# Four layers of convolution on one core: strips, a square root and stores of the last two layers in another order

### What does this kernel compute?

```python
def reference(x, ...):
    x = x + _L0_conv_ref(_gn(x), ...)   # a 3x3 convolution, a position-dependent 3x3 filter, another 3x3
    x = x + _L1_conv_ref(_gn(x), ...)   # Hartley transform, 32x32 modes mixed, back, with a refinement
    x = x + _L2_conv_ref(_gn(x), L2_conv_alpha, L2_conv_beta, L2_conv_kernels)
    x = x + _L3_conv_ref(_gn(x), L3_conv_K)
    return x

def _gn(v, G=32, eps=1e-5):
    ...
    m = jnp.mean(g, axis=(2, 3, 4), keepdims=True)
    s = jnp.var(g, axis=(2, 3, 4), keepdims=True)
    return ((g - m) / jnp.sqrt(s + eps)).reshape(v.shape)

def _L2_conv_ref(x, alpha, beta, kernels):
    ...
    k = jnp.einsum('a,ahw->hw', alpha[:8], kernels)
    out = _depthwise3x3(x, k)
    return out + x * beta[0] + _highpass(x) * alpha[8]

def _L3_conv_ref(X, K):
    ...
    out = lax.conv_general_dilated(Xr, K, window_strides=(STRIDE, STRIDE), padding=[(PAD, PAD), (PAD, PAD)], ...)  # 9x9, one kernel for all channels
```

### What does the change do?

`MID` falls from 15 to 12, so strips 12, 13 and 14 follow layer 2's convolution, on TensorE and on VectorE. Before TensorE's sum for the statistics of layer 2 stand three strips of the rest instead of two. ScalarE prepares group 3 of layer 3 before the square root of layer 2 and not behind it. SyncE issues stores and loads of groups behind other strips; the store of group 2 moves from strip 18 to strip 1 of the next step, and for the last image behind all strips.

```diff
--- before.py
+++ after.py
@@ -1448,7 +1448,7 @@
     FIRST = NI - LAG
     NW = len(STRIPS)
     UNITS = GROUPS * NW
-    MID = 15
+    MID = 12
     QP = QUADS + 2
     with ExitStack() as ctx:
         def sb(name, shape, dt=F32):
@@ -1617,20 +1617,22 @@
                         if u + NW < UNITS:
                             to_strip(b - 1, u + NW)
                         from_strip(b - 1, u)
-                        if u == 5 and b > 1:
+                        if u == 1 and b > 1:
+                            store(b - 2, 2)
+                        if u == 6 and b > 1:
                             replace(b - 2, 2)
                             store(b - 2, 3)
-                        if u == 11:
+                        if u == MID - 1:
                             if b > 1:
                                 replace(b - 2, 3)
                             store(b - 1, 0)
-                        if u == MID:
+                        if u == MID + 1:
                             replace(b - 1, 0)
                             store(b - 1, 1)
                         if u == 18:
                             replace(b - 1, 1)
-                            store(b - 1, 2)
                 if b == B:
+                    store(b - 1, 2)
                     store(b - 1, 3)
 
             straight_steps(body)
@@ -1688,11 +1690,10 @@
                     act.activation(B3[:, :, :, :].rearrange("p a k m -> p (a k) m").rearrange("p k (o f) -> p k o f", f=PHASES),
                                    B3R.rearrange("p a k m -> p (a k) m").rearrange("p k (f o) -> p k o f", f=PHASES),
                                    ACT.Copy).then_inc(b_hi, 1)
-                if here:
-                    std(2, b)
                 if before:
                     by_phase(b - 1, 1 - s, 3, ALL)
                 if here:
+                    std(2, b)
                     act.wait_ge(scale_done[2], b + 1)
                     for q in range(NT):
                         normalised(b, s, q)
@@ -1814,11 +1815,11 @@
                     if here and n + 2 < NI:
                         columns(b, n + 2)
                 if before:
-                    convolve3(b - 1, range(FIRST, FIRST + 2))
+                    convolve3(b - 1, range(FIRST, FIRST + 3))
                 if here:
                     sums(2, b)
                 if before:
-                    convolve3(b - 1, range(FIRST + 2, MID))
+                    convolve3(b - 1, range(FIRST + 3, MID))
                 if here:
                     if not before:
                         pe.wait_ge(b_lo, 1)
```

### Where does the old version spend its time?

One profiled execution on the slowest core, in us unless ns is written; L12 is line 12 of the kernel. 1 busy time (PEld: TensorE's weight loads), 2 busy tenths in 40 slices (PEclk: granted clock), 3 DMA queues, 4 the chain that ended last, 5 costly groups with the idle time before them and its releaser, 6 DMA issues. The chain is left out here.

```text
span 3871.4 us, 75188 instructions
## 1 busy us (share of the span) xinstructions
PE 3235.5 (84%) x23384; PEld 2438.6 (63%) x23384; DVE 2850.5 (74%) x4717; ACT 1414.8 (37%) x2349; POOL 2362.2 (61%) x1289
## 2 busy tenths in 40 slices
PE   0089999999999999999997765777638889888896
PEld 0068888888888888888885665555625555445552
DVE  4579999999999999999996654767546546555561
ACT  0043333333333333333331221667124444434442
POOL 0068988998988889898986000444034555555553
PEclk9999999999999999999999777989769999999998
DMA  9623333333333333333333698634843565765647
GB/s 223 149 73 97 89 97 92 93 94 91 98 90 97 90 95 94 92 97 91 98 90 84 254 204 184 152 100 119 145 135 82 130 161 124 192 147 142 162 105 188
DMA packets 600138, 478.12 MB, mean 124 GB/s; under 512 B 104657, under 2 KB 516113, under 8 KB 595089
## 3 DMA queue, kind: packets, MB, share of 16 engines
q1 hardware_dynamic: 596864, 472.57, 49.5%
q10 hardware_dynamic: 3088, 2.90, 0.3%
HBM read 258.28 MB, written 71.30 MB: 85 GB/s over the span
## 5 line engine op out<-in xcount | busy, mean ns | idle before, releaser
L415 POOL TENSOR_TENSOR c_pr<-c_pr 128x1024 f32<-128x1024 f32 x384 | 962.4, 2506 | 31.4 <-DVE c_pr L586 11.8
L586 DVE SCALAR_TENSOR_TENSOR c_pr<-c_p,b3p,c_x0o 128x512 f32<-128x512 f32 x640 | 475.4, 745 | 78.8 <-PE c_p L544 69.2
L1788 PE MATMUL s_pc<-s_gw,s_b 128*128 128x512 f32 x960 | 455.2, 625 | 74.2 <-DMA s_gw<-s_g 61.2
L595 DVE SCALAR_TENSOR_TENSOR c_py<-c_x0o,c_w,c_py 128x512 f32<-128x512 f32 x640 | 476.3, 744 | 25.2 <-ACT c_py L461 24.9
L544 PE MATMUL c_p<-c_yh,w_hi 128*128 128x512 f32 x1152 | 456.5, 396 | 9.1 <-DVE c_pr L586 7.9
L544 PE MATMUL c_p<-c_yl,w_hi 128*128 128x512 f32 x1152 | 455.3, 395 | 0.0
L544 PE MATMUL c_p<-c_yh,w_lo 128*128 128x512 f32 x1152 | 454.4, 394 | 0.0
L1288 POOL TENSOR_TENSOR r_out<-r_x,r_out 128x1024 f32<-128x1024 f32 x64 | 154.1, 2408 | 476.2 <-DVE r_out L1357 476.1
L441 POOL TENSOR_TENSOR c_xl<-c_x,c_xh 128x650 fp32r<-128x650 f32 x128 | 217.7, 1701 | 270.8 <-ACT c_xh L494 270.8
L1788 PEld LDWEIGHTS s_pc<-s_gw,s_b 128*128 128x128 f32 x960 | 184.7, 199 | 307.0 <-issue 239.1
L470 ACT ACTIVATE c_th<-c_to 128x650 fp32r (+1 forms) x128 | 95.9, 749 | 650.4 <-PE c_pf L513 576.7
(11 more groups left out here) (221 smaller groups left out, 6995.3 us busy)
## 6 DMA issues: line engine op xcount, KB each, us to landing
s_gw<-s_g SPq DMA_DIRECT2D x160, 272.0 KB, 5.5
c_x<-in_x_rows_dram SPq DMA_DIRECT2D x256, 160.0 KB, 3.2
c_x0o<-c_x0e SPq DMA_DIRECT2D x256, 130.0 KB, 2.4
st_x<-in_x_dram SPq DMA_DIRECT2D x64, 512.0 KB, 15.6
c_to<-c_te SPq DMA_DIRECT2D x256, 128.0 KB, 2.5
c_xr<-in_x_dram SPq DMA_DIRECT2D x256, 128.0 KB, 2.8
x<-c_out SPq DMA_DIRECT2D x256, 128.0 KB, 2.5
a_x<-x SPq DMA_DIRECT2D x64, 512.0 KB, 7.4
```

The source lines that it names most:

```text
L415: pool.tensor_tensor(PR[:, 2 * k:2 * k + 2, :], PR[:, 2 * k - 2:2 * k, :], PR[:, 2 * k:2 * k + 2, :], ALU.add).then_inc(add_done, 1)
L586: dve.scalar_tensor_tensor(rows(PR[:, k, :] if k < 8 else PL[:, m.s, :]), rows(p3[k % 3][:, :]), t.b3p[:, bass.ds(m.b, 1), k], shifted(m, ...
L595: dve.scalar_tensor_tensor(y, shifted(d, k), w1[:, k:k + 1], y, ALU.mult, ALU.add)\
L1788: ins = pe.matmul(pC[u % 3][:, :], B3[:, kind, quad, :], GW[:, strip_of(u)[1], :, quad:quad + QUADS], start=(quad == 0), stop=(quad == 2))
```

### How long did it take before?

| | before |
|---|---|
| time, median of 3 runs | 3876.09 us (3872.45 to 3878.28) |
| profiled execution | 3873.3 us, span 3871.4 us |
| TensorE matmul / weight load, busy | 3235.5 us (84%) / 2438.6 us (63%) |
| VectorE / ScalarE / GpSimd, busy | 2850.5 (74%) / 1414.8 (37%) / 2362.2 us (61%) |
| mean granted clock of TensorE | 0.947 |

### What was predicted before the run?

TensorE was taken to bound each image of layers 2 and 3. Per image -8.8 + 1.6 - 2.2 + 1 = -8.4 us, in seven images -59 us, gave 3817 us, 8 in 10 between 3795 and 3852.

### Faster or slower?

About level: a run takes 0.36% less time than it did.

The changed kernel takes 3865.74 us (median of 7 runs, 3853.49 to 3868.21) against 3876.09 us before (7 runs, 3869.38 to 3882.99): a ratio of 0.9964, with a 95% interval of 0.9950 to 0.9978. It is faster by some 10 us, where 59 were forecast; 3865.74 lies above the stated range of 3795 to 3852. The profiled execution spans 3854.9 us.

What follows compares the result with a forecast made beforehand.

Steps and rivals of the forecast that it cites:

- Three strips leave the path in front of the convolution: Between layer 2's sum and its convolution: three strips remain instead of seven, start 12.2 us after the sum, 8.8 us saved.
- a wait of 3.86 us for VectorE to free a PSUM buffer: Behind layer 2's sum: PSUM buffers come free about 3.2 us after it, plus 0.6, before the three strips' 8.4 us.
- ScalarE's group of layer 3 in the idle time before the square root: Before layer 2's normalisation: the 4.99 us group fits into 15.31 us of idling, readying layer 2's first tile some 5 us earlier.
- three strips more behind layer 3's sum would fill the 8 us: Behind layer 3's sum: 8.3 us of strips enter the stretch holding 8.04 us of waiting; next first strip only 1.6 us later.
- the slow strip: Next image's first strip, 4.99 us after its wait for a window: it loses its extra 2.2 us.
- the window of the last strip: Strip 19's window, behind two loads and two stores in SyncE's queue: 1 us an image taken back.
- The last image: Counted among the seven images in which both layers run, each forecast to save 8.4 us.
- The other side: Loads and stores ahead of strip 19's window hold it and SyncE up 10 us more an image: 3887 us; slower: 0.06.

### Why was the prediction wrong?

The main cause of the small gain: what three strips fewer give in front of layer 2's convolution, 5.9 us an image, is lost again behind it, because the moved strips did not, as forecast, fill the wait for the next image's first window. DMA work made that wait, the strips brought more of it, and the wait stayed, now in front of the last strip. The time from layer 3's sum to the next image's first strip grew from 26.8 to 32.4 us. With 2 MB of loads and stores moved out of that stretch, into the convolution, and nothing else altered, no strip waited for a window, the stretch fell to 26.6 us and the changed kernel from 3866 to 3824 us. But the kernel before, with the same 2 MB moved, took 3826 us, with a stretch of 20.5 us: there the change gives 6.0 us an image in front and costs 6.1 behind, since no wait is left to fill. So neither with those transfers in the stretch nor without them do the moved strips bring much, and the 59 us were not to be had from them.

Point by point:

- **Three strips leave the path in front of the convolution: right, but sized too large.** The forecast was 8.8 us an image (some 21 us less 12.2), measured are 5.9 (20.0 to 14.1 us). One part is that a single image was read, at 21.0 us, where the seven average 20.0. The other is mostly that the three strips take 9.93 us and not 8.4: they start 4.35 us behind the sum, after a wait of 3.86 us for VectorE to free a PSUM buffer (3.8 us were forecast), and the first of them runs at a granted clock of 0.53, near 1.2 GHz.

- **ScalarE's group of layer 3 in the idle time before the square root: it fits there, and pays nothing.** With the old order put back into the changed kernel it took 3863 us against 3866.

- **The step that failed: three strips more behind layer 3's sum would fill the 8 us in which TensorE waited for the next image's first window, "while the windows have arrived".** The forecast for all behind the sum was 0.4 us more (1.6 of strips, 2.2 less for the slow strip, 1 for the window of the last strip, strip 19), measured are 3.7 (5.6 more up to the first strip, 1.9 less from there to layer 2's sum). The wait was not room but the time of the transfers ahead of that window: the DMA engines were 0.93 busy over 22.8 us there. The moved strips bring their own windows and results into the same stretch. In one image DMA work rose from 0.93 x 22.8 = 21.2 to 0.88 x 28.3 = 24.9 us: windows 3.3 us more, results 3.1, loads 0.8, and 3.5 less for a store of 1 MB that had left. The wait came back at strip 19 (4.49 us), and with it a slow strip (4.27 us where 2.84 is usual); the forecast had taken the slow strip out and put none back.

- **The last image was counted like the other six.** It has no convolution behind it that could gain, and its stretch grew by 5.3 us (21.2 to 26.5) although TensorE had waited 11.54 us in it. The next strips' windows stand in SyncE's queue behind the result of strip 19, which three strips more make later: the first of them is now issued at 3770.12 us, 21.1 us behind the sum (before, at 3786.88, 15.4 us behind it).

- **The other side was named rightly, loads and stores ahead of strip 19's window, and priced as a small term of 1 us.** Only its cause was too narrow: with those loads and the store issued one strip later, behind that window, strip 19 started on time, the next image's first strip waited 6.71 us, and the kernel took 3873 us. In this trial the amount of work due in the stretch counted, and not its order.

- **What made the change faster at all** is SyncE's new order. With the strips moved but the stores and loads behind the same strips as before, the kernel took 3888 us, slower than before by 0.26% (0.15 to 0.37%). The new order takes the store of group 2 out of the stretch and issues the loads and the store behind strip 13 instead of strip 15; no run parts the two.

By the measured stretches the sum is -5.9 x 7 + 3.7 x 6 + 5.3 = -13.8 us, of the same size as the 10 us between the medians and the 16.5 between the two profiled executions that the stretches are read from.

Why was there room in the convolution? SyncE's queue is in program order and stood at the window of strip 17, whose place comes free only when TensorE has done strip 12, behind the convolution; so the next load was issued only then, and over 25 us the DMA engines were 0.06 busy. SyncE's waits in the changed kernel, 3112 to 3400 us (us in total, times, longest), have this stand as their longest, 25.0 us:

```profile
SPq L272 <- PE s_pc L1789: 82.1, 9, 25.0
```

The Trainium skill's page "DMA: Bandwidth & Descriptors" (section "Anatomy of one DMA — SWDGE (gpsimd) path") says that the DMA engines do not wait on semaphores, and that any such wait happens on the issuing sequencer before dispatch. That section is about DMAs that GpSimd issues; for SyncE's, this case's trace agrees: the wait is on its queue, and with the loads and the store put ahead of it, they were issued at 3130 and 3134 us, within the convolution.

What stays open: whether the changed kernel would profit further from moving the remaining loads of the stretch, or from issuing the next image's windows ahead of strip 19's result, was not tried.

### What carries over to other kernels?

A wait for a DMA is room for moved work only if the transfers ahead of it end early; read the DMA share of that stretch first, and if it is near 1, work that brings its own transfers lengthens the wait that it was to fill. Then look for a stretch in which the DMA engines stand still because an in-order queue waits for something else, and put loads and stores ahead of that wait: here one move of 2 MB an image was worth 1.3% on the kernel before and 1.1% on the changed one. Once such a wait is gone, moved work costs its own time wherever it stands: three strips gave 6.0 us in one place and took 6.1 in the other. And check in the last image, too, what a rearrangement costs where nothing follows to gain from it.

### What did the hardware show that was not expected?

The same amount of data took the DMA engines longer when more of it was strips. Before the change 22.8 us at 261 GB/s are 5.95 MB, in 21.2 us of busy time; after it 28.3 us at 214 GB/s are 6.06 MB, in 24.9 us. By packet sizes, in the changed kernel's stretch, 1 MB of stores (512 bytes a packet) took 3.3 us of the 16 engines' time, loads (4096 bytes) 3.7, strips' results (2048 bytes) 4.1 and strips' windows (2176 bytes) 5.5; before the change it was 3.3, 3.3, 3.6 and 4.9. So the kind of a transfer counted and not its bytes alone, and most kinds took longer in the changed kernel. Why the windows are the slowest is not shown.

A wait of 3.86 us, with an idle 1.31 us before the sum ahead of it, was enough to slow the strip behind it. Windows of the changed kernel over the sum with the wait, over the strip that follows, and over the two strips behind it; the granted clock is the third number from the end:

```profile
3218.30:3222.60 4.30, 0.49 (x2) 0.30 (x2) 3.02 (x13) 1.01 (x3) 0.00 (x0) 0.67 0.00 0
3222.66:3226.90 4.24, 4.24 (x6) 1.87 (x7) 1.04 (x2) 4.15 (x9) 2.60 (x2) 0.53 0.63 170
3226.90:3232.50 5.60, 5.60 (x15) 2.48 (x14) 1.38 (x2) 2.59 (x5) 2.58 (x2) 1.00 1.05 300
```

The strip's six matmuls fill 4.24 us at a clock of 0.53, close to the lower level of 1.2 GHz, where at 2.4 GHz a strip takes 2.84. The Trainium skill's page "TensorE: Matmul & The Clock Gate" (section "What's actually happening") says that the engine's default state is throttled and that activity releases it; the rows agree, with a clock that fell in the wait and was 1.00 again behind the first strip. This wait and the one of 4.49 us before strip 19 (4.27 us for the strip) each cost about 1.4 us more than their length, the wait of 8.04 us before the change (4.99 us for the strip) 2.2 us more; behind the wait of 1.02 us in the kernel before with the 2 MB moved the strip took 2.84 us. With the loads and the store in the convolution, the wait before strip 19 is closed and the clock of that stretch is 1.00; the wait behind layer 2's sum is there as before, with a strip at a clock of 0.61.
